# Layer 0 of a modulated 1-D convolution chain: two operand parts joined into one of high and low rows

## The chip, the cores and the metric

One core of one Trainium2 chip. The metric is the device time of one execution in microseconds (us), lower is better. Before: 1190.76 us, the median of three runs (1188.53 to 1195.97).

## What is computed

The input `x` has 128 samples of 32 channels and 512 positions. Four convolution layers with three taps, each with weights scaled per sample by a style vector and normalised ("demodulated"), are followed by a mixture of experts over the 4096 rows of 512 numbers, and the result is added to `x`:

```python
# layers: 'same', 'upsample' (+blur), 'same', (blur+) 'downsample'
s = style @ mw.T + mb
weight = SCALE * w * s[:, None, :, None]
demod = lax.rsqrt(jnp.sum(weight * weight, axis=(2, 3)) + EPS)
weight = weight * demod[:, :, None, None]
out = jax.vmap(_conv_same)(x, weight) + b[None, :, None]      # layer 0
...
scores = jax.nn.sigmoid(h @ gate_w.T) + bias                  # 16 experts, top 4
z = silu(h @ Wg.T) * (h @ Wu.T);  out = sum(cw * (z @ Wd.T)) + shared expert
return x + out
```

## The kernel before

**Layout.** A block is four samples: 128 rows of (sample, channel) in memory. There are 32 blocks (G). For the convolutions the 512 positions of a sample are split by remainder: the partition is (position mod 4, channel), 128 in all, and the free index is (sample 0 to 3, position div 4), 4 x 128 columns. Layer 0 then needs two matrices: with the first (m = 0) the four remainders of one group of positions meet each other, with the second (m = 1) the outputs of remainder 2 and 3 meet the inputs of remainder 0 and 1 of the following group. So the second matrix has rows that are not zero only for input partitions 0 to 63. The input is stored with two more groups per sample (VP = 130 columns) so that m = 1 can read one column further to the right.

**High and low parts.** TensorE works in the reduced float type `float32r`. To get float32 accuracy each operand is split into a high part, rounded to that type, and a low part, the rest. A product is then three matmuls: high by high, low weights by high data, high weights by low data. ScalarE writes the high part (an activation that also scales by the style `s`), VectorE the low part (the same product minus the high part, `scalar_tensor_tensor`). `hi_passes` issues the two matmuls with high data, `lo_passes` the one with low data (lines 222 and 229 in the profile, whoever calls them).

**The convolution loop.** One `body(g)` per block on each engine, each engine with its own order of work, joined by semaphores. TensorE's order in body g is: layer 0 of block g+1 (`layer0`), transposes of block g-2's convolution output (L1232), layer 1 of block g, layer 3 of block g-1, in one body of four the prefix sums of the routing, the shared expert's up projection for block g-2 (needs `xt_hi`, `xt_lo`), layer 2 of block g, transposes of `z` (L1171), router logits (L1212, L1213), the shared expert's down projection (needs `zt_hi`, `zt_lo`). ScalarE's order: evacuations of layers 0 and 1 (`t`, L564) with `xt_hi` (L593) between them, layer 3 (`hrow`), `sg` (L613), `first_in` for block g+2 (L558), layer 2's first half, `zt_hi` (L622), layer 2's second half. VectorE's order: `x1p` (L776), the operand of layer 2 (L945 to L947), `xt_lo` (L939), `z` (L953, L954), `first_in` for block g+2 (L764), the operand of layer 3 from layer 2's first half (memset L981, cast L986, subtraction L759), `zt_lo` (L966), logits (L913), layer 2's second half (L977 to L986), `orow` (L996), the routing of four blocks spread over several bodies (choose, mark, settle, places). SyncE issues the loads of `xraw` and `xbase`, the stacking of `x1p` into `x1`, and the stores.

`first_in(g)` waits for the load of `xraw`, makes the four samples of `x0_hi` on ScalarE and, once these are done, the four of `x0_lo` on VectorE. `layer0(g)` waits for both. Before the loop `first_in(0)`, the demodulation factors (square root on ScalarE, reciprocal on VectorE), `layer0(0)` and `first_in(1)` run in the order of the code. After the loop the jobs of the experts run; they gather rows into `xg`.

Of the kernel before, what the change touches and what calls it, by code (L numbers as in the profile page):

```python
# [5 lines left out]
P = 128  # L6
# [5 lines left out]
ALU = mybir.AluOpType  # L12
# [2 lines left out]

def mk_adaln_ffn(nc, x, xq, styleT, taps, placed_taps, small, modT, gateT, Wup, Wdn, Sup, Sdn, out):
    B, C, L = x.shape
    NL, K = modT.shape[1], taps.shape[3]  # L20
    SD = styleT.shape[0]
# [13 lines left out]
    Q = P // C  # L35
    W = 2 * L // Q
    V = L // Q
    VP = xq.shape[3]
    STACKS = 4
    SCALE = 1.0 / float(C * K * K) ** 0.5  # L40
    assert L == 512 and H == L and C * NB == P and 2 * I == 512 and NL == 4 and K == 3
# [23 lines left out]
    with ExitStack() as ctx:  # L65

        def sb(name, shape, dt=F32):
            buffer = ctx.enter_context(nc.sbuf_tensor(name, shape, dt))
            size = 2 if dt == BF16 else 4
            for n in shape[1:]:  # L70
                size *= n
            if 0 < size % 64 <= 32:
                ctx.enter_context(nc.sbuf_tensor(f"{name}_gap", [P, 8], F32))
            return buffer
# [48 lines left out]

        xraw = sb("xraw", [P, 2, NB, VP])
        xbase = sb("xbase", [P, 2, L])

        x0 = [sb("x0_hi", [P, NB, VP], F32R), sb("x0_lo", [P, NB, VP], F32R)]

        x1p = sb("x1p", [P, 2, NB, V], F32R)

# [60 lines left out]
        gid = sb("gid", [P, 2], I32)  # L193
        sid = sb("sid", [P, 2], I32)
        sid_next = sb("sid_next", [P, 2], I32)
        xg = sb("xg", [P, 2, H])
        yb = sb("yb", [P, 2, H])

        names = ("style_loaded taps_loaded placed_loaded0 placed_loaded1 placed_loaded2 bias_loaded gate_loaded iota_done consts_done dve_step mixed_ready pos_ready "
# [126 lines left out]
        @block.sync  # L326
        def _(sp):

            sp.dma_start(modwt[:], modT).then_inc(S["style_loaded"], 16)
            sp.dma_start(styt[:], styleT).then_inc(S["style_loaded"], 16)  # L330
            sp.dma_start(xraw[:, 0], xq[0]).then_inc(S["x_loaded0"], 16)
            sp.dma_start(placed[:, PLACED_UP:PLACED_DOWN], placed_taps[:, PLACED_UP:PLACED_DOWN]).then_inc(S["placed_loaded1"], 16)
            sp.dma_start(placed[:, PLACED_DOWN:], placed_taps[:, PLACED_DOWN:]).then_inc(S["placed_loaded2"], 16)
            sp.dma_start(gnat[:], gateT).then_inc(S["gate_loaded"], 16)

            sp.dma_start(wraw[:], Sup).then_inc(S["raw_loaded"], 16)
            sp.dma_start(wdraw[:], Sdn).then_inc(S["raw_loaded"], 16)
            sp.dma_start(xraw[:, 1], xq[1]).then_inc(S["x_loaded1"], 16)
            for g in range(2):
                sp.dma_start(xbase[:, g, :], x_rows[P * g:P * g + P, :]).then_inc(S[f"base_loaded{g}"], 16)  # L340

            sp.wait_ge(S["consts_done"], 1)
            sp.dma_start(h_rows[T:T + P, :], zrow[:]).then_inc(S["fill_written"], 16)
            sp.dma_start(lists.rearrange("(p n) w -> p n w", p=P), all_lists[:]).then_inc(S["fill_written"], 16)
            def stack(g):

                sp.wait_ge(S["x1_ready"], g * 2 + 2)
                if not (isinstance(g, int) and g == 0):
                    sp.wait_ge(S["l1_done"], g * 2)

                for plane, to, part, rows, back in ((0, 1, 0, 3, 0), (0, 0, 3, 1, 1), (1, 0, 1, 3, 0), (1, 3, 0, 1, -1)):
                    dst = slice(max(back, 0), V + min(back, 0))
                    src = slice(max(-back, 0), V + min(-back, 0))
                    sp.dma_start(x1[C * to:C * (to + rows), :, :, plane, dst].rearrange("p a b u -> p (a b) u").bitcast(F32),
                                 x1p[C * part:C * (part + rows), :, :, src].rearrange("p a b u -> p (a b) u").bitcast(F32)).then_inc(S["x1_stacked"], 16)

            stack(0)
            sp.wait_ge(S["x0_hi"], 1)
            sp.wait_ge(S["x0_lo"], 1)
            sp.dma_start(xraw[:, 0], xq[2]).then_inc(S["x_loaded0"], 16)  # L360

            def body(g, it, u):

                odd = g % 2 if u is None else (R + 1 + u) % 2
                if within(g, 3, G - LATE + 3):
                    sp.wait_ge(S["o_ready"], g - 2)
                    sp.dma_start(out[bass.ds(P * (g - 3), P), :], orow[:, 1 - odd, :]).then_inc(S[f"o_written{1 - odd}"], 16)
                    if within(g, 3, G + 1):
                        sp.dma_start(xbase[:, 1 - odd, :], x_rows[bass.ds(P * (g - 1), P), :]).then_inc(S[f"base_loaded{1 - odd}"], 16)
                if within(g, 0, G - 1):  # L370
                    stack(g + 1)
                if within(g, 1, G + 1):
                    sp.wait_ge(S["h_ready"], g)
                    for q in range(Q):
                        sp.dma_start(h_rows[bass.ds(P * (g - 1), P), q * (L // Q):(q + 1) * (L // Q)].rearrange("(b c) w -> c b w", b=NB),
                                     hrow[C * q:C * q + C, 1 - odd]).then_inc(S[f"h_written{1 - odd}"], 16)
                if within(g, 0, G - 3):
                    sp.wait_ge(S["x0_hi"], g + 2)
                    sp.wait_ge(S["x0_lo"], g + 2)
                    sp.dma_start(xraw[:, 1 - odd], xq[bass.ds(g + 3, 1)].rearrange("a p b v -> p (a b) v")).then_inc(S[f"x_loaded{1 - odd}"], 16)  # L380
                if isinstance(g, int) and g == 1:
                    sp.wait_ge(S["w_lo"], HC + IC)
                    load_expert(0)

            def load_expert(number):
                sp.dma_start(wraw[:], Wup[bass.ds(number, 1)].rearrange("a p c i -> p (a c) i")).then_inc(S["raw_loaded"], 16)
                sp.dma_start(wdraw[:], Wdn[bass.ds(number, 1)].rearrange("a p c h -> p (a c) h")).then_inc(S["raw_loaded"], 16)

            bodies(sp, body, G + 1)
            for n in range(G - LATE, G):  # L390
                sp.wait_ge(S["o_ready"], n + 1)
                sp.dma_start(out[P * n:P * n + P, :], orow[:, n % 2, :]).then_inc(S[f"o_written{n % 2}"], 16)
                if n + 2 < G:
                    sp.dma_start(xbase[:, n % 2, :], x_rows[P * (n + 2):P * (n + 3), :]).then_inc(S[f"base_loaded{n % 2}"], 16)

            sp.wait_ge(S["table_ready"], 1)
            experts = sp.value_load(meta[0:1, 1:2], min_val=1, max_val=E)
            with sp.Fori(0, experts) as i:
                sp.wait_ge(S["w_lo"], (i + 2) * (HC + IC))
                load_expert(sp.value_load(table[0:1, bass.ds(i + 1, 1), 0], min_val=0, max_val=E - 1))  # L400
            sp.wait_ge(S["raw_loaded"], (experts + 2) * 32)
            sp.sem_inc(S["landed_sp"], 1)
# [128 lines left out]
        def _(act):  # L531
# [20 lines left out]

            def first_in(g, par, k):

                act.wait_ge(S[f"x_loaded{par}"], 16 * (k + 1))
                land(act)
                for b in range(NB):
                    r = act.activation(x0[0][:, b], xraw[:, par, b], ACT.Copy, scale=s[:, 0, bass.ds(g * NB + b, 1)])  # L558
                r.then_inc(S["x0_hi"], 1)

            def evac(g, samples, src, dst, l, done):

# [153 lines left out]
        def _(dve):  # L716
# [42 lines left out]
                return dve.tensor_tensor(lo, src, hi.bitcast(F32), ALU.subtract)  # L759

            def first_in(g, par):
                dve.wait_ge(S["x0_hi"], g + 1)
                for b in range(NB):
                    r = dve.scalar_tensor_tensor(out=x0[1][:, b], in0=xraw[:, par, b], scalar=s[:, 0, bass.ds(g * NB + b, 1)],  # L764
                                                 in1=x0[0][:, b].bitcast(F32), op0=ALU.mult, op1=ALU.subtract)
                r.then_inc(S["x0_lo"], 1)

            for n in range(2):
# [382 lines left out]
        def _(pe):  # L1151
# [26 lines left out]
            def layer0(g):  # L1178
                if isinstance(g, int) and g == 0:
                    pe.wait_ge(S["wts_lo"], 1)  # L1180
                else:
                    pe.wait_ge(S["t1_ready"], g)
                dst = bank[0][:].rearrange("p (b v) -> p b v", b=NB)
                same = [columns(FIRST + m, P, lambda a: x0[a][:, :, m:m + V]) for m in range(2)]
                pe.wait_ge(S["x0_hi"], g + 1)
                hi_passes(pe, dst, same)
                pe.wait_ge(S["x0_lo"], g + 1)
                lo_passes(pe, dst, same).then_inc(S["l0_done"], 1)

            def prefix(number, many):  # L1190
# [229 lines left out]
def _laid_out(inputs):  # L1420
# [17 lines left out]
    def place(src, tap):  # L1438
# [7 lines left out]

    turned = cw.transpose(0, 2, 1, 3)
    placed = [place(turned[0], lambda q, j: j + Q * m - q) for m in range(2)]
    placed += [place(turned[2], lambda q, j: j + Q * m - q - 1) for m in range(2)]
    placed += [place(cw[1], lambda q, j: 1 - 2 * j + q + n) for n in range(4)]  # L1450
    placed += [place(turned[3], lambda q, j: j + Q * m - 2 * q - n) for n in range(4) for m in range(3)]
# [1 line left out]
                            np.tile(inputs["L0_ffn_bias"], (P, 1))], 1)  # L1453
    return {
        "x": x,
        "xq": xq,
        "styleT": style.T,
        "taps": cw.transpose(2, 0, 1, 3),
        "placed_taps": np.stack(placed, 1),
# [28 lines left out]
```

## Time and profile before

| | |
|---|---|
| median of three runs | 1190.76 us |
| the profiled execution | 1189.24 us |
| its span, first to last instruction | 1187.5 us |
| convolution loop, blocks 2 to 28 of the shared expert | 46.42 to 422.53 us |
| end of the convolution part and of the routing | 422.53 to 474.03 us |
| experts | 474.03 to 1187.5 us |

The profile is of one execution. Engines are called PE (matmul), PEld (weight load), DVE (VectorE), ACT (ScalarE), POOL (GpSimd) and SP (SyncE). Matmuls are pipelined: a row's duration is longer than the distance to the next row, and the distance is what a matmul costs in a stream. Idle time in front of an instruction stands in brackets with what ended it.

### The profile page before, as it was taken

The numbers are of one execution on the slowest core, as the hardware profiler recorded it, in microseconds if no ns is written. First come the engines' busy times: TensorE is split into PE (matmuls) and PEld (weight loads), VectorE is DVE, ScalarE is ACT, GpSimd is POOL, SyncE is SP. The second block draws the span as 40 slices with busy tenths as digits, with TensorE's granted clock in tenths as the row PEclk, the third lists the DMA queues.
The fourth block names the chain that finished last, engine by engine and source line by source line (L and its number), as shares of the span: only waits on it lengthen the run. The fifth ranks groups of instructions, "written<-read, shape, count | busy, mean of one in ns | idle before, by whom it ended". The sixth has DMA issues, their size and how long they took to land. (4 is left out here: it accounts for less than half of the span.)

```text
span 1187.5 us, 24525 instructions
## 1 busy us (share of the span) xinstructions
PE 1126.4 (95%) x7149; PEld 1008.7 (85%) x7150; DVE 798.9 (67%) x2060; ACT 517.7 (44%) x1246; POOL 538.1 (45%) x637
## 2 busy tenths in 40 slices
PE   4999999999999977789999999999999999999995
PEld 3788888888888866678999999999998999999995
DVE  8788887878788885645655656556567565555653
ACT  4777666666666663132322323223234232222321
POOL 1000414150505164545666566565656556656663
PEclk9999999999999997889999999999999999999998
DMA  7856566655565651257676666666666676665654
GB/s 239 204 143 159 144 157 152 160 145 148 143 158 150 154 124 38 65 156 161 123 155 118 151 120 113 159 112 157 125 159 152 157 159 119 112 113 107 115 114 71
DMA packets 140382, 163.64 MB, mean 138 GB/s; under 512 B 31456, under 2 KB 97088, under 8 KB 138816
## 3 DMA queue, kind: packets, MB, share of 16 engines
q0 software_dynamic: 35840, 74.87, 33.6%
q1 hardware_dynamic: 104176, 88.10, 27.5%
q10 hardware_dynamic: 336, 0.32, 0.1%
q8 instruction: 12, 0.20, 0.1%
q14 instruction: 18, 0.15, 0.0%
HBM read 74.58 MB, written 55.18 MB: 109 GB/s over the span
## 5 line engine op out<-in xcount | busy, mean ns | idle before, releaser
L433 POOL DMA_INDIRECT lists<-entry,place x128 | 127.2, 994 | 345.8 <-DVE place L899 292.5
L1388 PE MATMUL bank<-xt_hi,wup_hi 128*128 128x256 f32 x1104 | 278.5, 284 | 1.8 <-issue 1.8
L1388 PE MATMUL bank<-xt_hi,wup_lo 128*128 128x256 f32 x1104 | 278.3, 284 | 0.0
L479 POOL DMA_INDIRECT out_rows<-yb,sid x140 | 226.7, 1619 | 92.8 <-DVE yb L1123 68.7
L564 ACT ACTIVATE t<-bank,cB,cA 128x256 f32<-128x256 f32 (+1 forms) x384 | 176.9, 538 | 99.9 <-PE bank L229 95.9
L1388 PEld LDWEIGHTS bank<-xt_hi,wup_hi 128*128 128x128 f32 x1104 | 212.8, 193 | 5.8 <-issue 3.3
L1388 PEld LDWEIGHTS bank<-xt_hi,wup_lo 128*128 128x128 f32 x1104 | 213.0, 193 | 2.5
L465 POOL DMA_INDIRECT xg<-h_rows,gid x140 | 141.3, 1009 | 118.1 <-PE bank L1366 72.6
L1392 PE MATMUL bank<-xt_lo,wup_hi 128*128 128x256 f32 x1104 | 178.2, 284 | 0.0
L692 ACT ACTIVATE zt_hi<-z 128x256 fp32r<-128x256 f32 x138 | 57.8, 419 | 234.9 <-DVE z L1113 234.9
L1123 DVE TENSOR_SCALAR yb<-bank,all_lists 128x512 f32<-128x512 f32 x138 | 99.7, 748 | 88.1 <-DMA out_rows<-yb,sid 55.5
L1392 PEld LDWEIGHTS bank<-xt_lo,wup_hi 128*128 128x128 f32 x1104 | 153.2, 193 | 0.0
L688 ACT ACTIVATE sg<-bank 128x256 f32<-128x256 f32 x138 | 52.7, 382 | 210.9 <-PE bank L1392 210.8
L1404 PE MATMUL bank<-wdn_hi,zt_hi 128*128 128x512 f32 x276 | 115.1, 417 | 3.0 <-ACT zt_hi L692 3.0
L222 PE MATMUL bank<-x_hi,cwt_hi 128*128 128x512 f32 (+1 forms) x256 | 100.0, 394 | 10.7 <-ACT x_hi L558 7.0
L1406 PE MATMUL bank<-wdn_hi,zt_lo 128*128 128x512 f32 x276 | 108.6, 394 | 0.0
L1404 PE MATMUL bank<-wdn_lo,zt_hi 128*128 128x512 f32 x276 | 107.8, 391 | 0.0
L759 DVE TENSOR_TENSOR zt_lo<-z,zt_hi 128x256 fp32r<-128x256 f32 x138 | 58.8, 426 | 62.1 <-ACT zt_hi L692 62.1
L1113 DVE TENSOR_TENSOR z<-z,bank 128x256 f32<-128x256 f32 x138 | 58.1, 421 | 63.1 <-PE bank L1392 61.6
L229 PE MATMUL bank<-x_lo,cwt_hi 128*128 128x512 f32 (+2 forms) x384 | 96.4, 359 | 3.3 <-DVE x_lo L764 3.3
L222 PE MATMUL bank<-x_hi,cwt_lo 128*128 128x512 f32 (+1 forms) x256 | 99.3, 388 | 0.0
L1095 DVE TENSOR_TENSOR xt_lo<-bank,xt_hi 128x512 fp32r<-128x512 f32 x140 | 90.1, 685 | 5.7 <-ACT xt_hi L675 1.5
(245 smaller groups left out, 2092.3 us busy)
## 6 DMA issues: line engine op xcount, KB each, us to landing
x<-x1p SPq DMA_DIRECT2D x64, 384.0 KB
wraw<-in_Wup SPq DMA_DIRECT2D x11, 1024.0 KB, 7.6
xraw<-in_xq SPq DMA_DIRECT2D x32, 260.0 KB, 2.7
xbase<-in_x SPq DMA_DIRECT2D x32, 256.0 KB, 2.8
h_rows<-hrow SPq DMA_DIRECT2D x128, 64.0 KB
out_rows<-orow SPq DMA_DIRECT2D x32, 256.0 KB, 2.0
x<-x1p SPq DMA_DIRECT2D x64, 127.0 KB
wdraw<-in_Wdn SPq DMA_DIRECT2D x11, 512.0 KB, 10.1
```

The costliest lines, as they stand in the source:

```text
L222: r = pe.matmul(dst, lhs[a if data_moves else 0], rhs[0 if data_moves else a], start=n == 0 and a == 0, stop=False)
L229: r = pe.matmul(dst, lhs[0 if data_moves else 1], rhs[1 if data_moves else 0], start=False, stop=last and n == len(terms) - 1)
L433: pool.indirect_dma_start(out=lists, out_offset=bass.IndirectOffsetOnAxis(ap=place[:, home, r, k:k + 1], axis=0), in_=entry[:, home, r, k, ...
L465: pool.indirect_dma_start(out=xg[:, u, :], out_offset=None, in_=h_rows, in_offset=bass.IndirectOffsetOnAxis(ap=gid[:, u:u + 1], axis=0)).t ...
L479: pool.indirect_dma_start(out=out, out_offset=bass.IndirectOffsetOnAxis(ap=sid[:, u:u + 1], axis=0), in_=yb[:, u, :], in_offset=None, comp ...
L564: r = act.activation(dst[:, n], src[:, n], ACT.Identity, scale=cA[:, l, bass.ds(g * NB + b, 1)], bias=cB[:, l, bass.ds(g * NB + b, 1)])
L1095: dve.tensor_tensor(xt[1][:, u].rearrange("p c t -> p (c t)"), bank[4 + u][:], xt[0][:, u].rearrange("p c t -> p (c t)").bitcast(F32), ALU ...
L1123: dve.tensor_scalar(yb[:, u, :], bank[6 + u][:], all_lists[:, bass.ds(at + u, 1), 1], None, ALU.mult).then_inc(S["b_y"], 1)
L1388: pe.matmul(dst, lhs[a], rhs[0], start=k == 0 and a == 0, stop=False)
L1392: r = pe.matmul(dst, lhs[0], rhs[1], start=False, stop=k == HC - 1)
L1404: pe.matmul(bank[6 + u][:], zt[0][:, u, c, :], wdn[b][a][:, c, :], start=c == 0 and a == 0, stop=False)
L1406: r = pe.matmul(bank[6 + u][:], zt[1][:, u, c, :], wdn[b][0][:, c, :], start=False, stop=c == IC - 1)
```

## The change

The two parts that the second matrix needs from its 64 partitions, high and low, are put into one operand of 128 partitions, `x0c` ("x0_both"): partitions 0 to 63 hold the high part, 64 to 127 the low part of the same rows. The second matrix's 64 rows are stored twice, one below the other. One matmul with `x0c` then does the work of two; layer 0 has five matmuls instead of six. For this the rows are loaded twice by a second transfer (`xc`, already shifted by one column) into `xcraw`, which lies in the buffer `xg`; ScalarE writes the high part of all 128 partitions, and VectorE overwrites partitions 64 to 127 with the low part. The main operand shrinks from 130 to 128 columns per sample. The product now also holds low weights by low data.

```diff
-        xraw = sb("xraw", [P, 2, NB, VP])
+        xraw = sb("xraw", [P, 2, NB, V])
+        xg = sb("xg", [P, 2, H])
+        xcraw = xg[:].rearrange("p n (b v) -> p n b v", b=NB)
...
+        x0c = sb("x0_both", [P, NB, V], F32R)
...
             sp.dma_start(xraw[:, 0], xq[0]).then_inc(S["x_loaded0"], 16)
+            sp.dma_start(xcraw[:, 0], xc[0]).then_inc(S["x_loaded0"], 16)
...
                 if within(g, 0, G - 3):
-                    sp.wait_ge(S["x0_hi"], g + 2)
+
                     sp.wait_ge(S["x0_lo"], g + 2)
                     sp.dma_start(xraw[:, 1 - odd], xq[bass.ds(g + 3, 1)].rearrange("a p b v -> p (a b) v")).then_inc(S[f"x_loaded{1 - odd}"], 16)
+                    sp.dma_start(xcraw[:, 1 - odd], xc[bass.ds(g + 3, 1)].rearrange("a p b v -> p (a b) v")).then_inc(S[f"x_loaded{1 - odd}"], 16)
...
             def first_in(g, par, k):
 
-                act.wait_ge(S[f"x_loaded{par}"], 16 * (k + 1))
+                act.wait_ge(S[f"x_loaded{par}"], 32 * (k + 1))
                 land(act)
-                for b in range(NB):
-                    r = act.activation(x0[0][:, b], xraw[:, par, b], ACT.Copy, scale=s[:, 0, bass.ds(g * NB + b, 1)])
-                r.then_inc(S["x0_hi"], 1)
+                for dst, raw in ((x0[0], xraw), (x0c, xcraw)):
+                    for b in range(NB):
+                        r = act.activation(dst[:, b], raw[:, par, b], ACT.Copy, scale=s[:, 0, bass.ds(g * NB + b, 1)])
+                    r.then_inc(S["x0_hi"], 1)
...
             def first_in(g, par):
-                dve.wait_ge(S["x0_hi"], g + 1)
-                for b in range(NB):
-                    r = dve.scalar_tensor_tensor(out=x0[1][:, b], in0=xraw[:, par, b], scalar=s[:, 0, bass.ds(g * NB + b, 1)],
-                                                 in1=x0[0][:, b].bitcast(F32), op0=ALU.mult, op1=ALU.subtract)
+                for n, (rows, dst, hi, raw) in enumerate(((slice(0, P), x0[1], x0[0], xraw), (slice(P // 2, P), x0c, x0c, xcraw))):
+                    dve.wait_ge(S["x0_hi"], g * 2 + (n + 1))
+                    for b in range(NB):
+                        r = dve.scalar_tensor_tensor(out=dst[rows, b], in0=raw[rows, par, b], scalar=s[rows, 0, bass.ds(g * NB + b, 1)],
+                                                     in1=hi[rows, b].bitcast(F32), op0=ALU.mult, op1=ALU.subtract)
                 r.then_inc(S["x0_lo"], 1)
...
-                same = [columns(FIRST + m, P, lambda a: x0[a][:, :, m:m + V]) for m in range(2)]
-                pe.wait_ge(S["x0_hi"], g + 1)
+                same = [columns(FIRST, P, lambda a: x0[a][:])]
+                pe.wait_ge(S["x0_hi"], g * 2 + 1)
                 hi_passes(pe, dst, same)
                 pe.wait_ge(S["x0_lo"], g + 1)
+
+                for w in cwt:
+                    pe.matmul(dst, w[:, FIRST + 1, :], x0c[:], start=False, stop=False)
                 lo_passes(pe, dst, same).then_inc(S["l0_done"], 1)
...
+    placed[1] = np.concatenate([placed[1][:P // 2]] * 2)
...
-        "xq": xq,
+        "xq": xq[..., :V],
+        "xc": np.concatenate([xq[:, :P // 2, :, 1:V + 1]] * 2, 1),
```

## Rows read from the trace of the kernel before

**Rows 1.** The page, part 1: busy time of each engine, share of the span.

```profile
PE 1126.4 (95%) x7149; PEld 1008.7 (85%) x7150; DVE 798.9 (67%) x2060; ACT 517.7 (44%) x1246; POOL 538.1 (45%) x637
```

**Rows 2.** Stretches: length, busy PE, PEld, DVE, ACT, POOL (us), PE clock, DMA share, GB/s.

```profile
46.42:422.53 376.11, 376.11 (x2048) 318.75 (x2046) 309.15 (x956) 254.77 (x635) 88.51 (x89) 1.00 0.62 155
...
297.21:311.06 13.85, 13.85 (x75) 11.78 (x74) 11.57 (x35) 9.24 (x23) 8.43 (x9) 1.00 0.62 152
```

**Rows 3.** Three lines, whole span: count, shortest/median/longest in ns, first and last start.

```profile
L966 DVE TENSOR_TENSOR zt_lo<-bank,zt_hi x27: 416/418/421, 57.6 to 419.6; 128x256 fp32r<-128x256 f32 x27
...
L558 ACT ACTIVATE x_hi<-xraw,s x128: 388/395/447, 7.8 to 429.1; 128x130 fp32r<-128x130 f32 x128
...
L764 DVE SCALAR_TENSOR_TENSOR x_lo<-xraw,s,x_hi x128: 342/348/411, 9.2 to 431.0; 128x130 fp32r<-128x130 f32 x128
```

**Rows 4.** Timeline: start, duration (us); layer 0's first matmul, the transposes behind it.

```profile
309.64 0.39 PE L222 MATMUL bank<-x_hi,cwt_hi 128*128 128x512 f32 x1
...
311.06 0.60 PE L1232 MATMUL bank<-ident,hrow 128*128 128x128 f32 x4
```

**Rows 5.** Timeline of the same body, ACT from `first_in` to the next block's evacuation.

```profile
304.41 1.29 ACT L558 ACTIVATE x_hi<-xraw,s 128x130 fp32r<-128x130 f32 x4
...
305.77 1.02 ACT L564 ACTIVATE t<-bank,cB,cA 128x256 f32<-128x256 f32 x2
...
307.56 0.39 ACT L622 ACTIVATE zt_hi<-bank 128x256 fp32r<-128x256 f32 x1 [0.77 <-PE bank L1171]
...
311.63 2.43 ACT L564 ACTIVATE t<-bank,cB,cA 128x128 f32<-128x128 f32 x6 [2.77 <-PE bank L229]
```

**Rows 6.** Timeline of the same body, PE's weight loads of the down projection.

```profile
308.15 0.19 PEld L222 LDWEIGHTS bank<-wdn_hi,zt_hi 128*128 128x128 f32 x1
...
308.95 0.42 PEld L229 LDWEIGHTS bank<-wdn_hi,zt_lo 128*128 128x128 f32 x2
```

**Rows 7.** Timeline of the same body, DVE from `first_in` to `zt_lo`.

```profile
305.84 1.15 DVE L764 SCALAR_TENSOR_TENSOR x_lo<-xraw,s,x_hi 128x130 fp32r<-128x130 f32 x4 [0.42 <-ACT x_hi L558]
...
307.04 0.06 DVE L981 MEMSET t<- 64x2 f32 x1
...
308.21 0.42 DVE L966 TENSOR_TENSOR zt_lo<-bank,zt_hi 128x256 fp32r<-128x256 f32 x1
```

**Rows 8.** Timeline of the same body, two casts of DVE behind each other.

```profile
309.36 0.17 DVE L985 CAST x_hi<-t3f 64x4 fp32r<-64x4 f32 x1
309.54 0.43 DVE L986 CAST x_hi<-t 128x512 fp32r<-128x512 f32 x1
```

**Rows 9.** Timeline of the prologue, two operations of DVE with constant scalars.

```profile
21.18 0.29 DVE L807 SCALAR_TENSOR_TENSOR cA<-s 128x128 f32<-128x128 f32 x1
...
21.39 0.28 DVE L808 SCALAR_TENSOR_TENSOR cA<-d,s 128x128 f32<-128x128 f32 x1
```

**Rows 10.** Timeline of block 0, two matmuls behind a wait of PE.

```profile
30.73 0.50 PE L222 MATMUL bank<-x_hi,cwt_hi 128*128 128x512 f32 x1 [1.77 <-DVE x_hi L947]
...
31.06 0.40 PE L222 MATMUL bank<-x_hi,cwt_lo 128*128 128x512 f32 x1
```

**Rows 11.** Timeline of the body of rows 4, `xt_lo`, the up projection's low passes, `z`.

```profile
301.69 0.68 DVE L939 TENSOR_TENSOR xt_lo<-bank,xt_hi 128x512 fp32r<-128x512 f32 x1
...
302.79 0.88 PEld L229 LDWEIGHTS bank<-wup_hi,xt_lo 128*128 128x128 f32 x4
...
303.02 1.07 PE L229 MATMUL bank<-wup_hi,xt_lo 128*128 128x512 f32 x4
...
304.54 0.42 DVE L953 TENSOR_TENSOR z<-sg,bank 128x256 f32<-128x256 f32 x1 [0.89 <-ACT sg L613]
```

**Rows 12.** Timeline of the prologue: the reciprocal, `first_in(1)`, layer 0's wait.

```profile
11.17 1.75 DVE L782 RECIPROCAL d<-dv 128x256 f32<-128x256 f32 x1 [0.86 <-ACT dv L641]
...
24.32 1.15 DVE L764 SCALAR_TENSOR_TENSOR x_lo<-xraw,s,x_hi 128x130 fp32r<-128x130 f32 x4
...
25.52 1.22 PE L229 MATMUL bank<-x_lo,cwt_hi 128*128 128x512 f32 x2 [3.25 <-DVE x_lo L764]
```

More of the change, by code:

```diff
@@ L14, with mk_adaln_ffn @@
 AX_X = mybir.AxisListType.X
-def mk_adaln_ffn(nc, x, xq, styleT, taps, placed_taps, small, modT, gateT, Wup, Wdn, Sup, Sdn, out):
+def mk_adaln_ffn(nc, x, xq, xc, styleT, taps, placed_taps, small, modT, gateT, Wup, Wdn, Sup, Sdn, out):
     B, C, L = x.shape
@@ L37, in mk_adaln_ffn @@
     V = L // Q
-    VP = xq.shape[3]
     STACKS = 4
@@ L122, in mk_adaln_ffn @@
         wdn = [[sb(f"wdn{b}_{x}", [P, IC, H], F32R) for x in ("hi", "lo")] for b in range(2)]
-        xraw = sb("xraw", [P, 2, NB, VP])
+        xraw = sb("xraw", [P, 2, NB, V])
+        xg = sb("xg", [P, 2, H])
+        xcraw = xg[:].rearrange("p n (b v) -> p n b v", b=NB)
         xbase = sb("xbase", [P, 2, L])
-        x0 = [sb("x0_hi", [P, NB, VP], F32R), sb("x0_lo", [P, NB, VP], F32R)]
+        x0 = [sb("x0_hi", [P, NB, V], F32R), sb("x0_lo", [P, NB, V], F32R)]
+        x0c = sb("x0_both", [P, NB, V], F32R)
         x1p = sb("x1p", [P, 2, NB, V], F32R)
@@ L195, in mk_adaln_ffn @@
         sid_next = sb("sid_next", [P, 2], I32)
-        xg = sb("xg", [P, 2, H])
         yb = sb("yb", [P, 2, H])
@@ L338, in _ @@
             sp.dma_start(xraw[:, 1], xq[1]).then_inc(S["x_loaded1"], 16)
+            sp.dma_start(xcraw[:, 1], xc[1]).then_inc(S["x_loaded1"], 16)
             for g in range(2):
@@ L357, in _ @@
             stack(0)
-            sp.wait_ge(S["x0_hi"], 1)
+            sp.wait_ge(S["x0_hi"], 2)
             sp.wait_ge(S["x0_lo"], 1)
             sp.dma_start(xraw[:, 0], xq[2]).then_inc(S["x_loaded0"], 16)
+            sp.dma_start(xcraw[:, 0], xc[2]).then_inc(S["x_loaded0"], 16)
             def body(g, it, u):
```

## The prediction, made before the changed kernel was run

> **What bounds the kernel now.** I read the page first, then the engines' busy time by stretch, then one body of the convolution loop as a timeline. On the page TensorE (PE) is busy 95% of the span [rows 1]; the reader is to see that this doesn't tell what the change is worth, since it lives only in the first 430 us. In the 27 bodies from 46.42 to 422.53 us PE is busy for the whole 376.11 us, at the full granted clock (1.00, 2.4 GHz), and VectorE (DVE) for 309.15 [rows 2]; 27 is the count of the shared expert's `zt_lo` [rows 3], and 376.11 / 27 = 13.93 us is one body. So PE sets the pace there and waits for nobody. A matmul taken away is worth its full length as long as everything that PE needs is still ready when PE comes to it. That is the question for the timeline: how early is each thing? In the body from 297.21 to 311.06 (13.85 us) I looked for the smallest margins behind `first_in`, where the change adds work.
>
> **What is removed.** The six matmuls of layer 0 run from 309.64 to the transposes at 311.06 [rows 4]: 1.42 / 6 = 0.24 us each. One goes: -0.24 us for each of 32 blocks, -7.6 us if nothing else moved.
>
> **What is added on ScalarE (ACT).** Four more activations of 128x128 behind the four of `first_in`. Four take 1.29 us [rows 5] and one 0.395 [rows 3], so they start (1.29 - 0.395) / 3 = 0.30 apart. The new four run from 305.60 to 306.89, where layer 2's first evacuation stood (305.77). That one moves to 306.96, its pair ends at 307.98, and the shared expert's `zt_hi`, which ran at 307.56 after 0.77 us of waiting for PE, comes at about 307.90 and ends at 308.28 instead of 307.95. PE loads it as weights at 308.15 [rows 6] and would now do so at 308.33: 0.18 us late. The 2.77 us for which ACT idles ahead of the next `t` [rows 5] take up the rest.
>
> **What is added on DVE.** Four more subtractions, on partitions 64 to 127: four take 1.15 us [rows 7], one 0.348 [rows 3], spacing (1.15 - 0.348) / 3 = 0.27. No row shows this operation on 64 partitions; a cast of few elements on 64 takes 0.17 us [rows 8], so half the partitions make nothing nearly free, and I count the full price. The four need the new high parts: 306.89 plus the 0.14 us by which DVE started behind ACT (305.70 to 305.84), that is 307.03, when the first four are just over (306.99). Four times 0.27 puts the next instruction, the memset in layer 2's output, at 308.10 instead of 307.04.
>
> Two ends for this. Dearer: the memset starts 0.05 us behind the end of the last subtraction and not 0.27 behind its start [rows 7]; if that stays, it starts at 308.23. Cheaper: operations of this kind on 128x128 whose scalar is a constant start 0.21 apart [rows 9]; then 307.88. I take 308.10: the subtractions among themselves are the nearest rows, and waiting for the end goes with a change of the first partition. The cast that starts at partition 64 ends at 309.53 and the next, at partition 0, starts at 309.54 [rows 8], while the subtractions, all from partition 0, overlap by 0.08. The memset starts at partition 64, and after the change so does the instruction in front of it.
>
> A rule of the Trainium skill speaks of this pair: in "VectorE: DVE Perf Modes", section "Two Vector instructions with no wait between them", an instruction whose inputs or output start in another group of 32 partitions than those before it is held until all earlier ones have finished. The rows above agree with it; by it the sum stays as it is, and without it the dearer end holds.
>
> **What that does to PE.** DVE is 1.06 us late from there on. `zt_lo` stands three instructions behind the memset; it ran from 308.21 to 308.63 [rows 7] and now ends at 309.69. PE loads it as weights at 308.95 [rows 6], so it was early by 0.32 us, and that is gone. The load now starts at 309.74 (0.05 us after the end, as 25.47 to 25.52 in the prologue [rows 12]). In step, a load runs one matmul ahead of its own; a matmul that waited is followed by the next after 0.33 us rather than 0.24 [rows 10], since the next weights could not be loaded ahead. So the two low passes start at 309.75 and 310.08, and layer 0 at 310.32 instead of 309.64: **+0.68 us**. The 0.18 us at `zt_hi` lies inside this. Less the matmul: +0.44 us a body.
>
> What is queued behind DVE's lateness: layer 2's second half, `orow`, the routing, the next block's `x1p` and `x2`, and `xt_lo`. Against PE's new time DVE is 1.06 - 0.44 = 0.62 us late. `xt_lo` ended at 302.37, its weights are loaded at 302.79 and their matmul starts at 303.02 [rows 11]: PE loads at 303.04 and starts at 303.05, the second pass comes 0.09 later still, and PE loses 0.13 us. I count that in two bodies of four. In a third the prefix matmuls bring PE there later, by (13.93 - 13.85) x 4 = 0.3 us; in the fourth no routing work stands in DVE's queue ahead of `x1p`, and DVE waits for ACT there. Mean 0.07. Then DVE waits for `sg` (0.89 us idle at 304.54 [rows 11]), so the lateness ends there and doesn't pile up. Per body 0.44 + 0.07 = 0.51, times 27 = **+13.8 us**.
>
> **The prologue.** ACT's four for block 0 come ahead of the square root on which DVE's reciprocal at 11.17 rests [rows 12]: +1.2 us. DVE's `first_in(1)` at 24.32 starts that much later and has four more, +1.07, so `x0_lo(1)`, for which PE waits at 25.52, comes 2.3 later. Behind it stand three slow matmuls where there were two, but the next thing that PE waits for is DVE again (1.77 us idle ahead of 30.73 [rows 10]), so DVE's figure counts: **+2.3 us**. In blocks 0 and 1 PE waits often; I put the rest of them at 0, between -0.5 and +1.
>
> **At nothing.** The second load brings 128 x 512 x 4 bytes = 256 KB a body, 19 GB/s on top of 155, with the DMA engines 62% busy [rows 2]: about 0.7 then. It is issued a whole body ahead of its use, and that is its cover. The stacked `x1` shares the engines; if it landed later than PE's layer 1, PE would stall by what is over. SP issues one more DMA after its wait for `x0_lo`, which now comes some 1.2 us later; behind it in SP's queue stands the store of `orow`, which waits for DVE in any case. The wait for `x0_hi` that SP loses is implied by that for `x0_lo`. Layer 0 itself waits for nothing: both operands are ready by 308.2, two us ahead. The last blocks, where PE waits for the routing, and the whole second stage are as before.
>
> **Sum.** 13.8 + 2.3 = 16.1. The profiled execution took 1189.24 us (span 1187.5, and 1.74 around it), 1.5 below the median of the three runs, so it stands for them: **1205 us**, 1.2% above the median.
>
> **Rivals.**
> 1. *All of it is hidden; the matmul counts in full.* -7.6, 1182 us. It decides at `zt_lo`: late by less than 0.27 us (0.32 less 0.05), PE never notices; 1.06 is what I worked out. For it: DVE idles 0.89 us ahead of `z`. Against: that gap lies in front of the added work, not behind it. Chance 0.05. The section "Identifying the Most-Contended Engine" of the Trainium skill's "Perfetto Trace Analysis" would have this one: optimize the engine with the highest occupancy, here PE.
> 2. *DVE's block is cheap.* At 0.21 apart the lateness is 0.84, layer 0 starts 0.46 late, less 0.24, plus 0.07: 0.29 x 27 + 2 = 9.8, so 1199. For it: elements set part of the price, and 130 become 128. Against: the very operation is spaced 0.27. Chance 0.17.
> 3. *The memset is held all the same.* Lateness 1.19, per body 0.57 + 0.07 = 0.64, 17.3 + 2.3, so 1209. For it: the memset starts 0.05 behind the subtraction's end, not 0.01 as the cast does, so something else may hold it. Chance 0.2.
> 4. *More waits*: the lateness reaches PE at `x2` or the stacked `x1` as well, 0.3 us more in each body: +8, 1213. Against: no wait of PE in the loop now. Chance 0.06.
>
> **How the numbers follow.** My forecast has 0.52 (1202 to 1208: 0.1 us a body either way). The range goes from a little below the second rival, 1197, to the fourth, 1213; it leaves out the first and little more. About 1% (12 us) is what a measurement can tell from no change here. Faster by more than that is beyond what the matmuls are worth: 0.02. Within 1%: rivals 1 and 2 and a sixth of the forecast, 0.3. Slower by more: 0.68.
>
> **What would show it.** Right: bodies of about 14.4 us; PE or its weight load idle ahead of the low passes of the shared down projection, released by DVE's `zt_lo`, some 0.6 us, 27 times; the same at the up projection's `xt_lo`, smaller; layer 0 in 1.18 us; the reciprocal 1.2 us later. Wrong: no PE idle in the loop (rival 1); the memset 0.2 behind the start of the last subtraction (rival 2) or behind its end (rival 3); PE waiting for the DMA of `x`.

## The result, and the profile after

The changed kernel took **1207.05 us**, the median of ten runs (1205.52 to 1209.13); the kernel before, beside it on the same chip, took 1190.32 (ten runs, 1187.65 to 1195.97). The ratio is **1.0136, 95% interval 1.0119 to 1.0153**: slower by 16.7 us at the medians. 1205 was predicted, from 1197 to 1213.

The page after, part 1, answers to [rows 1]:

```profile
PE 1126.1 (93%) x7117; PEld 990.9 (82%) x7118; DVE 836.3 (69%) x2188; ACT 550.2 (46%) x1374; POOL 537.7 (45%) x637
```

What to see: 32 matmuls fewer, one per block, and PE is busy for the same 1126 us, while the span grew by 19.4. VectorE (DVE) and ScalarE (ACT) have 128 instructions more each. The page says that time came as idle PE, and not where. The stretches do (columns as in [rows 2]): the loop, the last bodies, the experts.

```profile
49.07:442.69 393.62, 382.14 (x2021) 310.37 (x2020) 339.53 (x1063) 281.17 (x743) 87.81 (x89) 1.00 0.58 167
442.69:496.15 53.46, 38.58 (x184) 32.41 (x182) 36.70 (x155) 25.44 (x63) 24.78 (x25) 0.84 0.26 68
496.15:1206.90 710.75, 678.38 (x4819) 627.97 (x4818) 419.24 (x849) 212.39 (x489) 420.70 (x506) 0.98 0.63 129
```

In the loop PE had no gap before (376.11 of 376.11 us); now it idles for 393.62 - 382.14 = 11.5 us, at the same full clock. The idle time is only a part of what the stalls cost: PE also counts as busy for 6.0 us more than before, with 27 matmuls fewer. That the page's sum for PE is the same as before is chance, since in the experts PE is busy 7.0 us less. A body takes 393.62 / 27 = 14.58 us instead of 13.93. Stretch by stretch against the profile before: the loop begins at 49.07 instead of 46.42 (+2.65), the loop +17.5, the last bodies 53.46 instead of 51.50 (+2.0), the experts 710.75 instead of 713.5 (-2.7). The sum is 19.4, that of the two spans; the profiled execution of after is 1.6 above its median and that of before 1.1 below its own, so the medians lie 2.6 less far apart.

The waits in the loop, 46 to 440 us (engine, line, what it waited for: total us, times, longest). Before, PE and its weight load (PEld) had none on DVE here:

```profile
PEld bank L231 <- DVE zt_lo L974: 22.1, 26, 0.9
...
PE bank L231 <- DVE zt_lo L974: 10.8, 26, 0.5
...
PEld bank L231 <- DVE xt_lo L947: 5.3, 13, 0.7
```

The timeline of one body, ACT and DVE between `sg` and the down projection's low passes; it answers to [rows 5 to 7]:

```profile
304.80 1.28 ACT L565 ACTIVATE x_hi<-xraw,s 128x128 fp32r<-128x128 f32 x4
...
304.94 0.42 DVE L961 TENSOR_TENSOR z<-sg,bank 128x256 f32<-128x256 f32 x1 [0.63 <-ACT sg L620]
...
305.98 1.28 ACT L565 ACTIVATE x_both<-xg,s 128x128 fp32r<-128x128 f32 x4
...
306.25 1.14 DVE L772 SCALAR_TENSOR_TENSOR x_lo<-xraw,s,x_hi 128x128 fp32r<-128x128 f32 x4
...
307.40 1.16 DVE L772 SCALAR_TENSOR_TENSOR x_both<-xg,s,x_both 64x128 fp32r<-64x128 f32 x4
308.06 0.37 ACT L629 ACTIVATE zt_hi<-bank 128x256 fp32r<-128x256 f32 x1
...
308.51 0.06 DVE L989 MEMSET t<- 64x2 f32 x1
...
309.69 0.42 DVE L974 TENSOR_TENSOR zt_lo<-bank,zt_hi 128x256 fp32r<-128x256 f32 x1
...
310.16 0.30 PEld L231 LDWEIGHTS bank<-wdn_hi,zt_lo 128*128 128x128 f32 x2 [0.84 <-DVE zt_lo L974]
310.16 0.73 PE L231 MATMUL bank<-wdn_hi,zt_lo 128*128 128x512 f32 x2 [0.40 <-DVE zt_lo L974]
...
310.73 0.39 PE L224 MATMUL bank<-x_hi,cwt_hi 128*128 128x512 f32 x1
...
311.20 0.39 PE L1198 MATMUL bank<-x_both,cwt_hi 128*128 128x512 f32 x1
...
311.90 0.60 PE L1243 MATMUL bank<-ident,hrow 128*128 128x128 f32 x4
```

Read it from DVE's `z`, which starts when ACT has made `sg`. From `z` to the memset it was 307.04 - 304.54 = 2.50 us before [rows 7, 11] and is 308.51 - 304.94 = 3.57 now: 1.07 later, and `zt_lo` with it. PE stands idle until it ends (310.11; the load starts at 310.16). Layer 0 itself has become shorter, 311.90 - 310.73 = 1.17 us instead of 1.42 [rows 4], and in the loop it waits for nothing.

Two bodies of four also have the smaller stall, at the up projection's `xt_lo` (to compare with [rows 11]):

```profile
317.10 0.68 DVE L947 TENSOR_TENSOR xt_lo<-bank,xt_hi 128x512 fp32r<-128x512 f32 x1
...
317.83 0.76 PEld L231 LDWEIGHTS bank<-wup_hi,xt_lo 128*128 128x128 f32 x4 [0.38 <-DVE xt_lo L947]
317.83 1.20 PE L231 MATMUL bank<-wup_hi,xt_lo 128*128 128x512 f32 x4
```

The prologue, to compare with [rows 10, 12]: the reciprocal at 12.19 instead of 11.17, layer 0 of block 1 got its last operand at 27.69 instead of 25.52, and the next wait of PE at 33.03 instead of 30.73. One wait is new: just ahead of the loop, at 48.27, layer 0 of block 3 waits for the joint operand.

```profile
12.19 1.75 DVE L790 RECIPROCAL d<-dv 128x256 f32<-128x256 f32 x1 [0.84 <-ACT dv L648]
...
27.69 0.80 PE L1198 MATMUL bank<-x_both,cwt_hi 128*128 128x512 f32 x1 [5.27 <-DVE x_both L772]
...
33.03 0.80 PE L224 MATMUL bank<-x_hi,cwt_hi 128*128 128x512 f32 x1 [1.12 <-DVE x_hi L955]
...
48.27 0.50 PE L1198 MATMUL bank<-x_both,cwt_hi 128*128 128x512 f32 x1 [0.98 <-DVE x_both L772]
```

### The profile page after: what moved, and what is told of

Its sections match the earlier page's. It is cut to its first block and busy times, and to the rows that moved or that the text cites. A ratio compares the mean times of both kernels' runs of the same rounds, so it can differ in the third digit from the quotient of the medians.

```text
span 1206.9 us, 24830 instructions
## 1 busy us (share of the span) xinstructions
PE 1126.1 (93%) x7117; PEld 990.9 (82%) x7118; DVE 836.3 (69%) x2188; ACT 550.2 (46%) x1374; POOL 537.7 (45%) x637
## 5 line engine op out<-in xcount | busy, mean ns | idle before, releaser
L1399 PE MATMUL bank<-xt_hi,wup_hi 128*128 128x256 f32 x1104 | 272.7, 280 | 1.9 <-issue 1.8
L1399 PE MATMUL bank<-xt_hi,wup_lo 128*128 128x256 f32 x1104 | 272.0, 279 | 0.0
L1399 PEld LDWEIGHTS bank<-xt_hi,wup_hi 128*128 128x128 f32 x1104 | 207.1, 188 | 6.7 <-issue 3.7
L1399 PEld LDWEIGHTS bank<-xt_hi,wup_lo 128*128 128x128 f32 x1104 | 207.0, 188 | 2.9
L1403 PE MATMUL bank<-xt_lo,wup_hi 128*128 128x256 f32 x1104 | 174.6, 279 | 0.0
L1403 PEld LDWEIGHTS bank<-xt_lo,wup_hi 128*128 128x128 f32 x1104 | 149.3, 188 | 0.0
L224 PE MATMUL bank<-x_hi,cwt_hi 128*128 128x512 f32 (+1 forms) x224 | 87.8, 395 | 11.3 <-ACT x_hi L565 8.2
L1118 DVE TENSOR_TENSOR z<-sg,bank 128x256 f32<-128x256 f32 x138 | 57.6, 418 | 50.7 <-ACT sg L695 47.0
L766 DVE TENSOR_TENSOR x_lo<-t,x_hi 128x512 fp32r<-128x512 f32 x128 | 88.9, 695 | 3.7
```

Source lines behind the costliest of these rows:

```text
L224: r = pe.matmul(dst, lhs[a if data_moves else 0], rhs[0 if data_moves else a], start=n == 0 and a == 0, stop=False)
L1399: pe.matmul(dst, lhs[a], rhs[0], start=k == 0 and a == 0, stop=False)
L1403: r = pe.matmul(dst, lhs[0], rhs[1], start=False, stop=k == HC - 1)
```

## The experiments

The theory: the saved matmul counts in full, and DVE's four added subtractions, standing ahead of `zt_lo`, cost more than it saves. Rivals: the cost comes by way of ACT, whose four added activations stand ahead of `zt_hi` and of what DVE waits for; it comes from the second transfer; or from the buffers, which the change moves to other addresses. Ratios below are against the kernel before, run beside each on the same chip. Stretches are cut as above, from the transposes of block 2 to those of block 29, so that each loop is 27 bodies.

**1. Only the matmul.** ScalarE and VectorE make the joint operand for block 0 alone. Every other block multiplies that old operand, so their layer 0 lacks its own second part; the loads stay. The other data route the rows otherwise, and the experts have 70 jobs instead of 69, so the total can't be compared, only the loop.

```diff
+                first = isinstance(g, int) and g == 0
-                for dst, raw in ((x0[0], xraw), (x0c, xcraw)):
+                for dst, raw in ((x0[0], xraw), (x0c, xcraw))[:1 + first]:
...
-                    r.then_inc(S["x0_hi"], 1)
+                    r.then_inc(S["x0_hi"], 1 if first else 2)
...          # and the same cut in VectorE's first_in
```

> Five matmuls, both loads, but the joint operand is made for block 0 alone: ScalarE's and VectorE's added four operations are left out for every other block (layer 0 of those blocks then uses old data for its second part). If the added operations are the whole cost: no wait of TensorE in the loop, body 13.93 - 0.24 = 13.69 us, 27 bodies -6.5 us, prologue some -1 against the changed kernel, so about 1184 us in all. If the second load or the joint operand's matmuls cost anything (rival: contention), bodies stay above 13.8 us.

Measured: 1190.4 us in all, ratio 1.0015 (1.0003 to 1.0027), with the job more. The loop took 370.98 us, 13.74 a body, and PE is busy in all of it:

```profile
46.79:417.77 370.98, 370.98 (x2020) 313.62 (x2019) 309.77 (x956) 253.51 (x636) 87.54 (x89) 1.00 0.63 177
```

PE has no gap left, though the second transfer runs as in the changed kernel (177 GB/s here, 155 in [rows 2]). So the transfer costs nothing in the loop, and five matmuls for six is a gain by itself.

**2. ACT's four alone.** They stay in every body but read zeros that lie on the chip; VectorE doesn't make the low rows after block 0. The second matrix thus contributes nothing after block 0.

```diff
-                for dst, raw in ((x0[0], xraw), (x0c, xcraw)):
+                for dst, raw, at in ((x0[0], xraw, par), (x0c, still, 0)):
...          # VectorE's first_in makes x0c for block 0 only; layer0 waits for both counts of x0_hi
```

> Of the added work only ScalarE's four activations stay (they read zeros that stay in place, and VectorE doesn't overwrite the low rows, so the low part of layer 0's second term is left out). My theory: ScalarE alone pushes layer 2's first evacuation from 305.77 to 306.96, its pair ends at 307.98 instead of 306.79, VectorE's memset waits for that and is 0.98 us late instead of 1.11, so most of the cost stays: body about 14.4 us, 27 bodies +13 against the kernel before. Rival (VectorE's own busy time is the cost): VectorE is back on time, only the 0.18 us at zt_hi is left, body about 13.85 us.

Measured: 1196.42 us, ratio 1.0063 (1.0046 to 1.008); the loop 386.70 us, 14.32 a body. Its waits from 46 to 430 us:

```profile
DVE t L992 <- ACT t L572: 21.0, 24, 1.0
...
PEld bank L231 <- DVE zt_lo L977: 15.3, 26, 0.8
...
PEld bank L231 <- DVE xt_lo L950: 4.5, 13, 0.4
```

The prediction did not have this path; it was expected before this run, with a body of 14.4 us. ACT's four push the first half of layer 2's evacuation back; DVE's memset, the first instruction that touches that `t`, now waits for it, up to 1.0 us, and `zt_lo` stands behind it. So ACT's added work reaches PE too, and by the same `zt_lo`, not by `zt_hi`.

**3. DVE's four alone.** VectorE's part stays in every body; ScalarE makes the joint operand's high rows for block 0 only, so later blocks use block 0's high rows.

```diff
-                for dst, raw in ((x0[0], xraw), (x0c, xcraw)):
+                for dst, raw in ((x0[0], xraw), (x0c, xcraw))[:1 + first]:
...          # VectorE as in the changed kernel
```

> Of the added work only VectorE's four subtractions stay (ScalarE writes the joint operand for block 0 alone; later blocks use old data there). My theory: they follow the first four without a wait, the memset is 1.08 us late, body about 14.5 us, 27 bodies +15 against the kernel before; so either half alone costs nearly what both cost together. Rival (ScalarE's delay is the cost, VectorE has room): body 13.7 to 13.8 us.

Measured: 1208.72 us, ratio 1.0167 (1.015 to 1.0185); the loop 393.30 us, 14.57 a body, as in the changed kernel with both:

```profile
PEld bank L231 <- DVE zt_lo L975: 21.5, 26, 0.9
...
PE bank L231 <- DVE zt_lo L975: 10.2, 26, 0.5
...
PEld bank L231 <- DVE xt_lo L948: 5.4, 13, 0.7
```

The two costs don't add: DVE's alone gives the whole of it, and ACT's runs in parallel, shorter. With DVE's four alone moved away, ACT's would be left, as in experiment 2.

**4. The kernel before at the changed kernel's addresses.** Nothing is computed otherwise; `xg` is declared earlier and a spare buffer fills the place of the joint operand. From `x1p` on every buffer lies where the changed kernel has it; the buffers in front of it (`xg`, `xbase` and layer 0's operands) lie at most 128 bytes off.

```diff
         xraw = sb("xraw", [P, 2, NB, VP])
+        xg = sb("xg", [P, 2, H])
         xbase = sb("xbase", [P, 2, L])
...
+        spare = sb("spare", [P, 464])
         x1p = sb("x1p", [P, 2, NB, V], F32R)
```

> The kernel before, all instructions kept, with its buffers at the addresses that they have in the changed kernel. If the shorter expert stage of the changed kernel (710.8 instead of 713.5 us, matmuls 118 instead of 120 ns apart) comes from where the operands lie: expert stage about 711, total -3 us, loop as before (13.93 us a body). If it is chance from run to run: 713.5 and no change in the total.

Measured: 1185.63 us, ratio **0.9973 (0.9962 to 0.9985)**: the same work is 3 us faster. Its loop, its experts, and the experts of the kernel before:

```profile
45.20:423.29 378.09, 378.09 (x2048) 318.35 (x2046) 309.73 (x956) 253.53 (x635) 88.39 (x89) 1.00 0.56 154
```

```profile
474.51:1183.90 709.39, 678.62 (x4819) 627.96 (x4818) 419.18 (x849) 211.47 (x489) 421.00 (x506) 0.98 0.66 130
```

```profile
474.03:1187.50 713.47, 685.38 (x4818) 637.08 (x4818) 418.45 (x849) 212.20 (x489) 420.63 (x506) 0.98 0.62 129
```

The loop is 2.0 us longer than in [rows 2] with the same 2048 matmuls and no gap, so they lie further apart. In the experts PE is busy 6.8 us less, and there the two kernels' clocks differ at the start: over the first 59 us the granted clock was 0.84 before (474.03 to 533.49 us) and 0.88 here (474.51 to 533.63). Behind that, at 1.00 up to the last 30 us, PE was busy 619.95 us for 4454 matmuls before, 0.1392 each, and 617.42 us for 4472 here, 0.1381 each. So the addresses are worth some 0.0011 x 4818 = 5 of the 6.8 us, as an estimate; the rest goes with the clock, as far as these figures tell. Experiment 3, at the new addresses but with 0.84 over its first 59 us, has 682.61 us of busy PE in its experts, between the two. This kernel is therefore the one to compare a body with: 378.09 / 27 = 14.00 us. The matmul is then worth 14.00 - 13.74 = 0.26 us a body (experiment 1), and the stalls cost 14.58 - 13.74 = 0.84 in the changed kernel, 14.57 - 13.74 = 0.83 with DVE's four alone and 14.32 - 13.74 = 0.58 with ACT's alone.

**5. The joint operand made earlier.** The same work as in the changed kernel. ScalarE makes the joint operand's rows ahead of `hrow`, which moves into the time for which ACT waited for PE ahead of `sg`; VectorE overwrites the low half ahead of `z`, where it waited for ACT. The main operand's four stay where they were.

```diff
+                if within(g, 0, G - 2):          # ScalarE, ahead of hrow
+                    act.wait_ge(S["l0_done"], g + 2)
+                    first_both(g + 2, odd, half(g, it, u, -2))
...
+                if within(g, 0, G - 2):          # VectorE, ahead of z
+                    first_half(g + 2, odd, 1, 1)
...
-                    first_in(g + 2, odd)         # VectorE, behind z
+                    first_half(g + 2, odd, 0, 2).then_inc(S["x0_lo"], 1)
```

> The changed kernel with the joint operand's work moved: ScalarE writes its high part ahead of layer 3's evacuation (hrow), VectorE its low part ahead of z, both for the same block as before and some 3 us earlier in the body; nothing is left out. My theory (the cost is not the added work but that it stands ahead of zt_hi and zt_lo): ScalarE waited 1.0 us ahead of sg and VectorE 0.9 ahead of z, the work fills these, zt_lo comes within 0.1 us of its old time, no wait of TensorE; body 13.74 to 13.8 us (the 14.00 of the kernel before at these addresses, less 0.26), prologue +2.6 as in the changed kernel, expert stage -4: about 1183 us, ratio 0.995. Rival (VectorE and ScalarE have no room left for 1.1 us wherever it stands, at 11.6 of 13.9 us busy): bodies of 14.2 us or more with waits at other places, 1197 us or more.

Measured: **1186.4 us** (twelve runs, 1183.78 to 1189.63), ratio **0.9973 (0.9962 to 0.9985)**: faster than both kernels. The loop, and PE's waits for the two low parts from 46 to 440 us:

```profile
47.52:420.02 372.50, 372.21 (x2021) 312.63 (x2019) 339.65 (x1063) 281.96 (x744) 87.58 (x89) 1.00 0.62 176
```

```profile
PEld bank L231 <- DVE xt_lo L966: 1.5, 6, 0.3
...
PEld bank L231 <- DVE zt_lo L995: 0.9, 2, 0.7
```

What to see: ACT and DVE are busy for the same 282 and 340 us as in the changed kernel, and PE's idle time falls from 11.5 to 0.3. Only the place in the queues differs, and it is worth 393.62 - 372.50 = 21.1 us. The body of 13.80 us keeps 0.21 of the matmul's 0.26. Against experiment 4, the kernel with these addresses, the loop gains 5.6 us and the total nothing (1186.4 and 1185.63, each 0.9973 of the kernel before): the loop begins 2.3 us later, since the prologue is as in the changed kernel, and the profiled experts took 711.85 us instead of 709.39, with PE busy for the same 678.7 us, which is not explained.

**6. `xt_lo` first.** In the changed kernel VectorE makes `xt_lo` ahead of layer 2's first operand instead of behind it.

```diff
-                    if ph == 1 and stage:
+                    if ph == 0 and stage:
                         dve.wait_ge(S["xt_hi"], g - 1)
```

> The changed kernel, VectorE makes xt_lo ahead of both halves of layer 2's operand and not between them. My theory: the wait of TensorE at the up projection (13 bodies of 27) goes, some 0.25 us each, about -3 us against the changed kernel, the wait at zt_lo stays (27 times 0.7). Rival (the up wait is only the later end of the same lateness, and TensorE loses the time again at layer 2 or at zt_lo): no change against the changed kernel.

Measured: 1200.61 us, ratio 1.009 (1.0074 to 1.0106), 6.4 us below the changed kernel's median (5.5 by the two ratios). The wait for `xt_lo` is gone, that for `zt_lo` is as before; from 60 to 420 us:

```profile
PEld bank L231 <- DVE zt_lo L974: 21.7, 25, 1.1
...
PE bank L231 <- DVE zt_lo L974: 10.7, 25, 0.6
```

The loop took 391.25 us, 2.4 less than the changed kernel's: that is the price of the `xt_lo` stall, 2.4 / 13 = 0.18 us each, 0.09 a body in the mean. The larger part of the 6.4 us lies elsewhere: the last bodies took 48.9 us instead of 53.5. The first of them (439.73 to 451.26 us) took 11.53 us at a granted clock of 1.00, in the changed kernel 15.08 at 0.77. Why the clock stayed up here is open.

**7. The halves swapped.** ScalarE and VectorE make the joint operand first and the main one second, so that the memset, which starts at partition 64, stands behind an instruction that starts at partition 0.

```diff
-                for n, (rows, dst, hi, raw) in enumerate(((slice(0, P), x0[1], x0[0], xraw), (slice(P // 2, P), x0c, x0c, xcraw))):
+                for n, (rows, dst, hi, raw) in enumerate(((slice(P // 2, P), x0c, x0c, xcraw), (slice(0, P), x0[1], x0[0], xraw))):
...          # ScalarE the same; layer0 waits for both counts of x0_hi
```

> The changed kernel with the order of the two halves of first_in swapped on ScalarE and VectorE: the low rows of the joint operand (partitions 64 to 127) first, then the main operand's (from partition 0), so the memset at partition 64 follows an instruction at partition 0 again. If the memset is held until the end of what is in front of it only where the first partition changes: it starts 0.05 us behind the last subtraction's end (in the changed kernel 0.05 ahead of it), zt_lo 0.1 us later, +2 to +3 us in the 27 bodies against the changed kernel. If the partition plays no part: no difference in the loop.

Measured: 1211.24 us, ratio 1.0188 (1.017 to 1.0205), 4 us above the changed kernel's median (6 by the two ratios); the loop took 396.58 us, 3.0 more (0.11 a body). DVE in one body:

```profile
307.64 1.16 DVE L772 SCALAR_TENSOR_TENSOR x_both<-xg,s,x_both 64x128 fp32r<-64x128 f32 x4
308.82 1.14 DVE L772 SCALAR_TENSOR_TENSOR x_lo<-xraw,s,x_hi 128x128 fp32r<-128x128 f32 x4
310.02 0.06 DVE L989 MEMSET t<- 64x2 f32 x1
```

The memset now starts 0.06 us behind the end of the last subtraction (308.82 + 1.14 = 309.96). In the changed kernel it starts 0.05 **before** that end (307.40 + 1.16 = 308.56, memset at 308.51). It is so in each of the 27 bodies of either run. The start-to-start distance from the first of the four grows from 1.11 to 1.20 us, which is most of the 0.11. At the other seam, from one four to the next, the second starts 0.01 to 0.02 behind the first's end in either order, in the bodies shown.

## Why the prediction held, and where it didn't

**The bound.** PE without a gap before, and everything decided by the smallest margin behind `first_in`: shown. Experiment 5 leaves all the added work in and takes away the stall by its place alone, so neither the amount of work on DVE and ACT nor the transfer is the cause.

**The matmul.** -0.24 us was predicted; experiments 1 and 4 give -0.26 at the addresses of the changed kernel.

**DVE's lateness.** 1.06 us at the memset was predicted, 1.07 is read. Half the partitions at the full price was right: four of 64 partitions take 1.16 us, four of 128 take 1.14. The choice between the two ends was right too. The memset keeps the distance of the subtractions where both start at partition 64, and is held to the end of its forerunner where that starts at partition 0 (experiment 7). The rule of the Trainium skill in "VectorE: DVE Perf Modes", section "Two Vector instructions with no wait between them", would have it so, and the trace agrees on both sides: 0.05 us before the end in the one order, 0.06 behind it in the other. Rival 3 fell with that, though its time, 1209, is close to what was measured.

**The stall at `zt_lo`.** +0.68 us was predicted. Of the 0.84 that the stalls cost, 0.09 is `xt_lo`'s (experiment 6), so this one costs about 0.75. The place and the number of times, 27, were right.

**ACT.** That the joint operand's activations lie inside DVE's stall holds for the changed kernel (0.84 us a body with them, 0.83 without, experiment 3). The path was given wrongly: the step watched `zt_hi`, 0.18 us late, and overlooked that DVE's memset waits for the evacuation that is pushed back. By that path ACT's four alone cost 0.58 us a body. In the changed kernel it hides behind DVE's own four; a cheaper DVE block, rival 2 with 0.46 + 0.07 = 0.53, would by this estimate have run into it at a little more than its own price.

**The stall at `xt_lo`.** In two bodies of four, as predicted (13 times in 27), at 0.18 instead of 0.13 us each, 0.09 instead of 0.07 in the mean.

**At the same address.** The sum took the rest of the kernel as unchanged. Experiment 4 shows that it isn't: the buffers that the change moves make the loop's matmuls 2.0 us longer in all (0.07 a body) and those of the experts shorter. Against that kernel the change costs 1.0136 / 0.9973 = 1.0163, about 19 us. With it the body closes: 13.93 + 0.07 - 0.26 + 0.84 = 14.58 measured, against 13.93 - 0.24 + 0.68 + 0.07 = 14.44 predicted.

**The prologue.** +2.3 us predicted, +2.30 at the wait at 33.03 and +2.65 at the start of the loop. The figure holds by two misses that cancel: the reciprocal came 1.02 later, not 1.2, and DVE's `first_in(1)` took 27.67 - 25.33 = 2.34 us up to the next instruction where it took 25.37 - 24.32 = 1.05, so 1.29 more and not 1.07. The rest of blocks 0 and 1, put at 0, was not nothing: layer 0 of block 3 waits 0.98 us for the joint operand. It hardly shows in the +2.65, since the profiled execution of before had a granted clock of 0.62 from 31.0 to 35.5 us, where the changed kernel and experiment 4 had 1.00. Against experiment 4, whose loop begins at 45.20, the prologue costs 3.87 us.

**The last bodies and the second stage.** "As before" is the step that missed. The last bodies took 2.0 us more and the experts 2.7 less. The second goes in the main with the addresses and for a part with the clock at the start of the experts: experiment 4 has 4.1 less. The first is not settled. In the kernel before, the first of these bodies (from 422.53 us) was 11.67 us long at a granted clock of 1.00; the changed kernel's (from 442.69) was 15.08 us at 0.77; in experiment 4 it was 13.13 at 0.87. Between before and experiment 4 the waits don't make the difference: PE idles 1.82 and 1.80 us in this body and is busy 9.85 and 11.33. In the changed kernel it idles 2.42 and is busy 12.66, so there too most of the difference is longer busy time at a lower clock. What made the clock fall earlier, no run here shows.

The total fits partly because misses cancel: the loop gave 17.5 us in the profiles where 13.8 were predicted, the end +2.0 and the experts -2.7 where none was, and the two profiled executions lie 2.6 us further apart than the medians. Rival 1 would have held only if the work stood elsewhere: experiment 5 is that case for the loop, where PE is busy throughout. The section "Identifying the Most-Contended Engine" of the Trainium skill's "Perfetto Trace Analysis", which asks to optimize the most occupied engine first, names the right engine; the row that decided was still the 0.32 us by which `zt_lo` was early [rows 6, 7].

## What to carry to other kernels

Before trading work of a saturated engine for work of two others, find the first instruction that the saturated engine takes from behind the added work, and by how much it is early; an edit that is dearer than that margin has to go to another place in the queue, where its engine waits anyway. Look at both helpers' queues, since a second path just below the first comes up as soon as the first is mended. And when an edit moves buffers, run the old kernel at the new addresses, or the shift of the whole kernel is booked to the edit.

## What the runs showed of the hardware that was not expected

The distance between matmuls in an unbroken stream depends on where their operands lie in the on-chip memory. With the same instructions and full clock, the loop's 2048 matmuls took 376.11 us at one set of addresses and 378.09 at another, while the experts' went the other way, from 0.1392 us each to 0.1381 (experiment 4). Which buffer does it was not tried.

On VectorE, the memset at partition 64 started 0.05 us before the end of an instruction that also starts at partition 64, and 0.06 us after the end of one that starts at partition 0 (experiment 7).
